# A four-layer adaLN stack on eight cores: pieces of the next set and the key loads placed around the first maxima of each attention

## The diff under test

For each attention a number of pieces beyond those of set 0 is made ahead of step 0: `ahead`, 6 in A2 and 7 in A3, and the plan for the rest starts from there. The turn of the first maxima is placed two pieces later in TensorE's order. In A2 the transfers of the first maxima are issued ahead of the wait for the second chunk's stores. In A3 the loads of the second two duos (pairs of heads) of each map are issued ahead of the maxima and get a semaphore of their own; the rest stays behind. The eight front products are set between pieces 0 to 7, the front context behind piece 11, the wait for its reading behind piece 14. In layer 1 the load of the gate rows (`arr(9)`) goes ahead of the eight broadcast loads.

```diff
+        self.ahead = 6 if causal else 7
@@ pieces_by
-        at, done = -1, due[0][1]
+        at, done = -1, sum(price[:self.last_piece[0] + 1 + self.ahead])
@@ plan_rows
-            if m == self.last_piece[0]:
+            if m == self.last_piece[0] + 2:
                 before.append(("max", 0))
@@ loaded
-            return [("a3_ld0", 64)] if i == 0 else [("a3_ld1", 64)] if i == 1 else [("a3_ld2", 128)]
+            group, m = divmod(i, a.maps)
+            return [(f"a3_ld{m}", 64)] if group == 0 else [("a3_ld2" if group == 1 else "a3_ld3", 128)]
@@ attention_transfers, A2
+                    if c == 1:
+                        maxima_transfers(sp, a, 0)
                     stores_done(sp, a, c)
                     if c == 0:
                         load(0, 0, DUOS, c, tok(c), "a2_ld0")
                         load(0, DUOS, a.duos, c, tok(c), "a2_ld1")
                     else:
-                        maxima_transfers(sp, a, 0)
                         load(0, 0, a.duos, c, tok(c), "a2_ld2")
@@ attention_transfers, A3
                 for m in range(a.maps):
                     load(m, 0, DUOS, 0, slice(0, SEQ), f"a3_ld{m}")
+                for m in range(a.maps):
+                    load(m, DUOS, 2 * DUOS, 0, slice(0, SEQ), "a3_ld2")
                 maxima_transfers(sp, a, 0)
                 for m in range(a.maps):
-                    load(m, DUOS, HEADS // HALVES, 0, slice(0, SEQ), "a3_ld2")
+                    load(m, 2 * DUOS, HEADS // HALVES, 0, slice(0, SEQ), "a3_ld3")
@@ spread_gates
                 sp.wait_ge(s("st_gate"), 16 * (n + 1))
+                if n == 0:
+                    sp.dma_start(arr(9)[0:E, 0:SEQ], gates.rearrange("e t k -> e (t k)")).then_inc(s("ld_gater"), 16)
                 for c, e in loads:
...
-            sp.dma_start(arr(9)[0:E, 0:SEQ], gates1.rearrange("e t k -> e (t k)")).then_inc(s("ld_gater"), 16)
@@ attention_products; maxima of VectorE likewise
             for kind, x in a.rows_before:
                 row_work[kind](x)
-            for part in amid:
-                part()
+                if kind == "piece" and x in amid:
+                    amid[x]()
@@ TensorE, layer 3
+            def front_read():
                 pe.wait_ge(s("front_made"), 6)
...
-            attention_products(pe, A3, [lambda t=t: front_values(t) for t in range(NT)] + [front_context])
+            last0 = A3.last_piece[0]
+            front = {t: lambda t=t: front_values(t) for t in range(NT)}
+            attention_products(pe, A3, {**front, last0 + 4: front_context, last0 + A3.ahead: front_read})
@@ VectorE, layer 3
-            maxima(dve, link, A3, [front_summed, front_done])
+            maxima(dve, link, A3, {A3.last_piece[0] + 2: front_summed, A3.last_piece[0] + 5: front_done})
```

More of the change, by code:

```diff
@@ L593, in value_products, with attention_products @@
                 pe.matmul(ps[:, V_BANKS[t % 4], 0:width], values_in(t), wv, start=True, stop=True).then_inc(s("att_vmm"), 1)
-        def attention_products(pe, a, amid=()):
+        def attention_products(pe, a, amid={}):
             n = a.name
@@ L1245, in other_parts, with maxima @@
             dve.tensor_tensor(ring[:, 2, 0:width], left, ring[:, 1, 0:width], ALU.subtract).then_inc(s("att_parts"), 1)
-        def maxima(dve, link, a, amid=()):
+        def maxima(dve, link, a, amid={}):
             n = a.name
```

## The program it belongs to

```python
# layer 1, feed-forward: 8 experts, the first one by the router, weighted by its probability
y = take_along_axis(einsum('bsd,eod->bseo', x, expert_w) + expert_b, top1)
out = y * weights
# layer 2, attention: 16 heads of 8, causal, ALiBi
scores = einsum('bhqd,bhkd->bhqk', q, k) * scale + alibi_bias
ctx = einsum('bhqk,bhkd->bhqd', softmax(scores), v)
# layer 3, attention: 16 heads, two maps with rotary embedding, not causal
probs = softmax(q1 @ k1.T * scale) - lam * softmax(q2 @ k2.T * scale)
out = einsum('bhij,bhjd->bhid', probs, v) @ W_proj.T
```

## Where the time went without the edit

| | |
|---|---|
| time, median of 3 | 637.6 us (636.56 to 637.7) |
| profiled execution, its own time | 638.56 us |
| its span, slowest core | 636.8 us (cores 620.2 to 636.8) |
| PE, DVE, ACT busy | 75%, 61%, 38% of the span |
| chain of waits | PE 49%, DVE 20%, DMA 10%, issue 8% |
| A2 steps | about 219 to 353 us |
| A3 pieces and steps | about 499 to 610 us |

### Its profile

How to read it: one execution, slowest core, us unless ns; L and a number is a source line. 1 busy time by engine, 2 the same in 40 slices (tenths; PEclk the granted TensorE clock), 3 DMA queues, 4 the chain that set the end, 5 groups by cost and what they waited for, 6 DMA issues and landing times.

```text
span 636.8 us, 8675 instructions; the slowest of 8 cores (620.2 to 636.8 us)
## 1 busy us (share of the span) xinstructions
PE 477.7 (75%) x3380; PEld 226.8 (36%) x3380; DVE 388.4 (61%) x785; ACT 242.1 (38%) x362; POOL 58.1 (9%) x100
## 2 busy tenths in 40 slices
PE   2832757668975399999999699999855363999984
PEld 2421423346433144433344454444322121333332
DVE  4899474653345388777841455545597653999703
ACT  3520332230012025557777322222132212888861
POOL 1022101110010000000000100000041000010100
PEclk9966579656676568889999979999975675999996
DMA  8400001912306750000000727000008275000000
GB/s 228 112 1 0 1 0 24 241 84 50 87 0 162 171 66 3 2 3 2 2 3 3 165 68 211 1 1 0 17 1 247 62 113 74 2 3 2 2 3 8
DMA packets 23791, 35.37 MB, mean 56 GB/s; under 512 B 2734, under 2 KB 16758, under 8 KB 23470
## 3 DMA queue, kind: packets, MB, share of 16 engines
q1 hardware_dynamic: 23750, 34.81, 23.5%
HBM read 27.39 MB, written 7.27 MB: 54 GB/s over the span
## 4 chain that ended last, share of the span: by engine, by line
PE 49%; DVE 20%; DMA 10%; issue 8%; ACT 6%; SPq 4%; POOL 2%; POOLq 0%; ACTq 0%; DVEq 0%
PE ps L681 9%; PE ps L663 5%; PE ps L918 4%; PE ps L927 4%; PE ps L929 4%; PE ps L638 4%; DVE mcol L1256 4%; ACT work L1078 4%; DMA ks<-kd 4%; DMA kd<-work 2%; DVE stats L1317 2%; DVE xn L1328 2%; PE ps L693 2%; PE ps L622 2%; DMA work<-gates 2%
## 5 line engine op out<-in xcount | busy, mean ns | idle before, releaser
L1256 DVE TENSOR_REDUCE mcol<-ps 128x2 f32<-128x1024 f32 (+3 forms) x160 | 164.2, 1062 | 55.2 <-PE ps L622 29.2
L1078 ACT ACTIVATE work<-ps 128x1024 f32<-128x1024 f32 (+3 forms) x160 | 141.5, 897 | 95.9 <-PE ps L663 47.2
L681 PE MATMUL ps<-work 128*32 128x256 f32 (+2 forms) x1216 | 93.2, 381 | 4.6 <-ACT xn L1060 4.3
L638 PE MATMUL ps<-ks,qs 48*128 48x512 bf16 (+4 forms) x320 | 62.9, 399 | 28.0 <-DMA ks<-kd 16.5
L663 PE MATMUL ps<-qs,ks 51*128 51x256 bf16 (+2 forms) x448 | 60.2, 313 | 9.5 <-DMA qs<-mpart 7.5
L1730 POOL TENSOR_TENSOR rstd<-var,mhalf 128x4 f32<-128x4 f32 (+1 forms) x21 | 21.7, 1034 | 271.6 <-DVE var L1323 225.5
L721 PE MATMUL ps<-ident,xn 128*128 128x128 f32 x72 | 19.9, 434 | 30.0 <-DVE xn L1328 29.2
L1596 DVE TENSOR_TENSOR work<-work,ps 128x512 f32<-128x512 f32 x32 | 21.9, 686 | 32.6 <-PE ps L929 29.4
L663 PEld LDWEIGHTS ps<-qs,ks 51*128 51x128 bf16 (+1 forms) x448 | 16.8, 95 | 69.0 <-issue 42.9
L1200 ACT ACTIVATE work<-ps 128x512 f32<-128x512 f32 x32 | 18.9, 597 | 59.1 <-PE ps L927 59.0
L622 PE MATMUL ps<-half 64*128 64x128 bf16 x512 | 39.7, 243 | 0.0
(11 more groups left out here) (256 smaller groups left out, 638.8 us busy)
## 6 DMA issues: line engine op xcount, KB each, us to landing
work<-gates SPq DMA_DIRECT2D x22, 256.0 KB, 9.7
work<-in_vpad SPq DMA_DIRECT2D x2, 2048.0 KB, 17.3
w<-in_w SPq DMA_DIRECT2D x1, 3072.0 KB, 24.8
kd<-work SPq DMA_DIRECT2D x6, 384.0 KB, 3.2
ks<-kd SPq DMA_DIRECT2D x4, 576.0 KB, 13.8
kd<-work SPq DMA_DIRECT2D x6, 256.0 KB, 3.5
work<-in_wmod SPq DMA_DIRECT2D x1, 1152.0 KB
work<-in_rope SPq DMA_DIRECT2D x1, 1024.0 KB, 6.6
```

What stands on the lines that cost most here:

```text
L638: last = pe.matmul(ps[:, 2 * a.buffer[use] + half, 0:keys], q_stack(a, qt // a.otiles)[rows, at, qt % a.otiles * P:(qt % a.otiles + 1) * P ...
L681: last = pe.matmul(ps[row:row + STRIP, AV_BANK, lo:hi], v[:, unit // a.maps, kt + j, sl], pslots[:, k % PSLOTS, sl % HALVES, j * a.qwidth ...
L1078: act.activation(pslots[:, k % PSLOTS, :, f:CH], ps[:, buffer:buffer + 2, f:CH], ACT.Exp).then_inc(s(n + "_exp"), 1)
L1256: dve.tensor_reduce(columns[:, i % 2, :, duo, qt % a.otiles, pc], ps[:, buffer:buffer + 2, 0:keys], AX.X, ALU.max).then_inc(s(n + "_mx"), 1)
```

## Timing with the edit

New time over old: 0.9666, so faster.

The changed kernel takes 615.69 us (613.61 to 616.33, 4 runs) against 637.31 us (636.56 to 637.7, 4 runs): ratio 0.9666, 95% interval 0.9643 to 0.969, or 21.6 us less. The profiled execution took 613.61 us, its slowest core spans 611.8 us (cores 602.0 to 611.8). Ratios leave out executions in which one die ran over 1% longer at a lower granted clock.

A forecast was written before the change was run, and what follows sets the result against it. The prediction took both attention stages to be held up by their start, their steps then running against PE and DVE. It summed 637.6 - 12.5 - 5 - 1.3 = 618.8 us, range 612 to 626.

The forecast's parts named there:

- term for layer 3's attention: Start of layer 3's attention: the state of 535.3 us is reached at about 521, saving 14 us, 12.5 after subtracting 1.5.
- wait of 9.9 us: Layer 3's attention: PE waits 9.90 us, until 534.89, for the key load issued behind the maxima.
- deduction of 1.5 us: Layer 3's attention: 1.5 us subtracted, as second set's maxima travel behind the largest load and front products may pace set 0.
- term for the gate rows: Layer 1, before the bias product: loading the gate rows first takes away PE's 1.35 us wait, counted as 1.3 us.
- term for layer 2's attention: Start of layer 2's attention: earlier maxima transfers and six pieces moved into the wait, counted as 5 us together.
- about 2.5 us earlier: Layer 2's attention: maxima transfers go before the wait for the stores, about 2.5 us earlier and no more.
- most comes back: Layer 2's attention: six pieces (about 4 us of DVE, 3 to 4 of PE) move into the wait; most is regained.
- way to slower: Both attention starts: maxima queue behind stores and early key loads, first scores some 10 us late, about 641 us; slower: chance 0.02.

## Review

### Why the prediction was right in its sum, and where its terms were not

The main cause of the 21.6 us is the start of layer 3's attention: from its first piece to its last weighted values it took 115.4 us before and 102.1 us after, 13.3 us less. ("Pieces" are scores that TensorE makes ahead, so that VectorE can take the row maxima of a set of heads from them.) What removed it is the load of the next sets' keys, split from the rest, issued ahead of the first maxima and counted by a semaphore of its own: with these undone together the kernel took 629.64 us, 15.0 us more.

**The term for layer 3's attention, 12.5 us, held.** The prediction said that the scores begin hardly earlier, that seven pieces fill the gap of VectorE while the maxima travel, and that the keys fetched ahead of the maxima remove a PE wait of 9.9 us. The first score came 17.5 us after the first piece against 17.9. The first weighted values came 23.1 us after the first piece against 36.4 (medians of the cores), which is the 13.3 us. The steady steps did not change (PE 14.63 of 15 us busy before and after). Of the two reasons for a deduction of 1.5 us one failed and one came. The second set's maxima behind the last load cost nothing: on no core does PE wait for a DMA behind the first score of this stage. But the front products, set between the pieces of the first set, did pace it: its maxima stood 9.6 us after the first piece on the two cores whose clock stood at 1.00 there, and 10.2 to 12.3 us on the other six, where it was at 0.50 for a part of the time; before it was 9.6 to 9.8 on all.

With the early key load and its semaphore undone PE waited 13.9 to 16.7 us for the keys where the old kernel had 7.4 to 9.9. With only the pieces ahead undone (and the turn of the maxima back in its old place) the kernel took 618.24 us, 4.2 us more. With both undone the stage took 116.5 us, as with the keys alone undone (116.8). So the pieces ahead gain 3.5 to 4.3 us if the keys are there, and nothing if they are not: they bring the need for the keys forward and the arrival stays. The move of the front products was never undone alone; in the run with both parts undone it was still in, and the stage was no shorter than before (116.5 against 115.4).

The prediction put the wait of 9.9 us down to the load being issued behind the maxima. The old trace shows a second reason: one semaphore counted all eight loads of both maps, and the waiting set needed the first map's alone, which had landed by 525.2 us, 0.2 us after PE began to wait; the second map's landed at 534.8. So in the old kernel a semaphore for each map would by this trace have saved nearly all of that wait without any change of order. With the seven pieces ahead it would not have been enough: there PE began to wait 19.6 to 22.7 us after its first piece and the first map's loads landed after 24.8 to 29.2, an estimated 5 to 7 us of the 14 to 17. How the 15.0 us divide between order, split and semaphore no run shows. The Trainium skill, "DMA: Bandwidth & Descriptors", section "Queues, rings and completion order", says that each DMA engine takes its descriptors in the order of its ring. The traces agree: the eight loads of the old kernel were issued from 511.9 to 516.5 us and landed in the order of issue, from 516.3 to 534.8.

**The term for the gate rows, 1.3 us, was mis-sized.** The prediction took the wait off (1.35 us) and kept the price of the work behind it. With the gate rows of layer 1 loaded last again that stretch took 31.5 us against 25.7, and the kernel 618.27 us, 4.0 us more by its ratio (the two intervals overlap; the stretch is clear). PE then waits 1.3 to 4.2 us on seven cores, and behind it the granted clock falls from 1.00 towards 0.50, that is from 2.4 towards 1.2 GHz: six expert products take 4.36 us instead of 2.84. Wait and clock cost about the same, 2.6 and 3.2 us. The old trace had shown it: on the core read for the prediction the granted clock was 0.50 from 169 to 175 us, right behind the wait, and two cores with waits of 1.6 and 1.7 us took 4.8 us longer for the stretch than one with none. There the waits were 0.99 to 1.72 us on five cores and none on three, so a part of the old stretch's 30.5 us was another thing, a clock of 0.81 (below). The Trainium skill, "TensorE: Matmul & The Clock Gate", section "What's actually happening", has TensorE's clock halved when the engine was idle and given back by activity. The traces agree in that the clock went from 1.00 to 0.50 behind the waits of 1.3 us and more here.

**The term for layer 2's attention, 5 us, was mis-sized, and two of its steps failed.** With all of it undone the kernel took 614.25 us, ratio 0.9664 against 0.9666: nothing that the time resolves (its interval is 0.4% to either side). The step "about 2.5 us earlier" gave 2.1, and missed a new wait: the two pieces of the next set that now stand ahead of the turn of the maxima waited 3.67 us for their own keys, so that the maxima, ready at 201.45, were turned at 203.11. With the pieces ahead taken out and the transfers left early, the first score came 11.1 us after the first piece, against 12.3 with them and 14.4 with neither. The step "most comes back" expected some 2.5 us from six pieces moved off a busy PE. The quickest cores show that much: 125.8 us for the steps with them, none under 128.0 without. But the median of the changed kernel is 128.2, as its clock fell on seven of eight cores in the last third, and the slowest core, which sets the time, had two such falls and took 133.1; in the kernel with the part undone it took 128.3. Such falls are found without the pieces ahead too. Counted over all traces, 36 of 40 cores have one in the five kernels with the pieces ahead, and 11 of 24 in the three without. That points at the pieces ahead, but each kernel was traced once, and what brings a fall stays open: on the changed kernel's core 6 it came behind a PE wait of 1.1 us, and its core 1, like core 6 of the kernel with the part undone, had the same wait and no fall.

**The sum came close partly by luck.** Taken from the kernels with a part undone, the parts are worth 17.1 us (layer 3's attention; 15.0 for the keys alone), 4.0 and nothing that the time resolves, where the prediction had 12.5, 1.3 and 5: two terms too small and one too large.

**A part of the difference between the two traces is no effect of the change.** The steps of layer 2's attention took 131.9 us in the old trace and 128.2 in the new, and still 128.2 with that part of the change undone. Four cores of the old trace ran a long stretch of them at a granted clock of about 0.81, and three others had falls to 0.50 in the last third; the one with neither took 128.4 us. The Trainium skill, "TensorE: Matmul & The Clock Gate", section "Seeing it yourself", describes a peak-current limit that holds a die at 13/16 of full speed, 0.81, once three of its cores are dense with matmuls. The level agrees, but here single cores of a die show it while others of the same die stand at 1.00. The traces' own times differ by 25 us and the medians by 21.6 because the old kernel's traced execution was 1.25 us above its median and the new one's 2.08 below.

The way to slower that the prediction named, maxima stuck behind stores and early key loads, did not come: the first scores came 2.0 and 0.4 us earlier.

### What to carry to other kernels

Work moved into a wait pays only when its own inputs are there: look for what it will wait for in turn, and have that issued ahead of the small transfers, in the order of need. Look also at what a semaphore counts: a wait can be for bytes that the waiting work doesn't need. Keep a short step that others wait for (a turn, a send) out from behind such work in one engine's order; here two pieces cost it 1.2 us. Price a wait of TensorE as the wait plus the half-clock stretch behind it, where the rows behind the wait show one.

### What the runs showed of the hardware

- Behind waits of 1.32 to 4.18 us the granted clock of PE fell to 0.50 for some us on seven cores; behind 0.99 us on one core of the kernel before it stayed at 1.00. Behind waits of 1.1 us in layer 2's steps it fell on one core and stayed at 1.00 on another.
- The granted clock stood at 0.81 in the same stretch on some cores (window 152 to 160 us of the kernel before: 0.81 on five cores, 0.88 on one, 1.00 on two), and between 0.93 and 1.00 on all eight in the changed kernel. With one plan for layer 2's steps, in one trace, a clock of 1.00 from 16 us on gave 128.0 us, 0.81 for about 60 us more and then 1.00 gave 132.9, and 0.81 with a fall to 0.50 besides 134.1 to 134.8.
- In layer 3 of the changed kernel the first set's maxima, with its eight pieces and the front products between them, were ready after 9.6 us where the clock stood at 1.00 and after 12.3 where it was mostly 0.50.
